# One-expert stages that look up their rows instead of sorting them, narrower expert copies, and other places for the routed look-ups and the semaphores

### Which function is being tuned?

```python
x = x + 0.5 * _L0_ffn_ref(_layernorm(x), ...)   # routed_moe: 32 experts, top 8, at most 256 rows each, plus a shared MLP
x = x + _L0_attn_ref(_layernorm(x), ...)        # gated_attention
x = x + 0.5 * _L0_ffn_ref(_layernorm(x), ...)
x = x + 0.5 * _L1_ffn_ref(_layernorm(x), ...)   # top1_moe
x = x + _L1_attn_ref(_layernorm(x), ...)        # retention
x = x + 0.5 * _L1_ffn_ref(_layernorm(x), ...)

def _L1_ffn_ref(x, router_w, router_b, w1, b1, w2, b2, game_emb):   # H, I, E = 128, 512, 8
    expert_idx = jnp.argmax(jnp.einsum('bsh,he->bse', x, router_w) + router_b, axis=-1)
    out = jnp.zeros_like(x)
    for e in range(E):
        mask = (expert_idx == e)[..., None]
        sel = x + 0.1 * game_emb[e]
        h = jax.nn.gelu(jnp.einsum('bsh,hi->bsi', sel, w1[e]) + b1[e], approximate=False)
        y = jnp.einsum('bsi,ih->bsh', h, w2[e]) + b2[e]
        out = jnp.where(mask, y, out)
    return out
```

### What was edited?

The one-expert stages no longer scatter tokens into slot order. The normalised rows are stored to DRAM in token order. Counts per expert and tile, the padding and each expert's first slot come from small matmuls. Row indices are then looked up three slot tiles at a time, 13 look-ups for 39 tiles: three before the tile loop, ten inside it, each a sequence TensorE, VectorE, TensorE, VectorE. GpSimd gathers each tile's rows by these indices, six tiles ahead, and still scatters each result. The expert's copy is 645 floats wide instead of 1157; TensorE reads the second matrix where it was loaded, at an address from a register that it loads once per tile. The loops are unrolled.

In the routed stages a look-up covers two experts instead of four, and those inside the steps come after the step's second layer instead of before the step. The choice is written contiguously and spread by ScalarE. All stages draw on two standing sets of semaphores, reset by SyncE during another stage; the clearing and the barrier between stages are gone.

```diff
-SLOT_TILES = 40
+SLOT_TILES = 39
+SETS1 = E1 * TILES // P
+LOOK = 3
+LOOKS = SLOT_TILES // LOOK
+XRING = 6
+UP_RING = 3
 EMB_AT = I1 + CH1
-W2_AT = EMB_AT + 1
-B2_AT = W2_AT + CH1 * H
-EXPERT_COLS = B2_AT + H
+B2_AT = EMB_AT + 1
+W2_AT = B2_AT + H
+EXPERT_COLS = W2_AT + CH1 * H
...
+    def next_stage(self):
+        new = [self.m.nc.alloc_semaphore(f"{self.kind}_{name}{len(self.indirect)}") for name in self.from_zero]
+        self.indirect += new
+        self.at.update(zip(self.from_zero, new))
+    def set_to_one(self, engine):
+        for handle in self.handles:
+            engine.sem_inc(handle, ONE)
+    def set_again(self, engine):
+        for handle in self.handles:
+            engine.sem_clear(handle)
+        self.set_to_one(engine)
...
-        SETS_EARLY = 2
-        SETS_BESIDE = {0: (2, 3), 1: (4, 5), 2: (6, 7)}
+        LEAD = 7
+        PAIRS_EARLY = 4
+        PAIRS_BESIDE = {n: range(PAIRS_EARLY * (n + 1), PAIRS_EARLY * (n + 2)) for n in range(3)}
...
                         ALU.mult).then_inc(y_ready, 1)
                     if n + 1 < STEPS0:
                         activated(n + 1)
+                    for q in PAIRS_BESIDE.get(n, ()):
+                        look_up(q)
...
-                for g in range(SETS_EARLY):
-                    look_up(g)
+                for q in range(PAIRS_EARLY):
+                    look_up(q)
...
+                def gather(expert):
+                    step = expert // 2
+                    if expert % 2 == 0:
+                        pool.wait_ge(slots, ONE + step + 1)
                         if step >= RING:
                             pool.wait_ge(gt_summed, ONE + step - RING + 1)
                             pool.wait_ge(weight_ready, ONE + 2 * (step - RING + 1))
                     for k in range(HALVES):
-                        n = GROUP * step + HALVES * expert + k
-                        pool.indirect_dma_start(got[:, u, HALVES * expert + k, :], None, dispatch,
+                        n = HALVES * expert + k
...
+                for expert in range(LEAD):
+                    gather(expert)
+                for expert in range(E0):
+                    step = expert // 2
+                    if expert + LEAD < E0:
+                        gather(expert + LEAD)
+                    if not expert:
+                        pool.wait_ge(sum_cleared, ONE + 32)
...
+                sp.dma_start(experts[:, :, 0:B2_AT], dram["L1_ffn_in"]).then_inc(experts_loaded, 16)
+                sp.dma_start(experts[:, :, B2_AT:W2_AT], dram["L1_ffn_b2"].broadcast_to([P, E1, H])).then_inc(experts_loaded, 16)
+                sp.dma_start(experts[:, :, W2_AT:], dram["L1_ffn_w2"]).then_inc(experts_loaded, 16)
+                if not last:
+                    m.signals["retention"].set_again(sp)
                 for u in range(RING):
...
+                def gather(n):
+                    if n % LOOK == 0:
+                        pool.wait_ge(slots, ONE + n // LOOK + 1)
+                    if n >= XRING:
+                        pool.wait_ge(xst_summed, ONE + n - XRING + 1)
+                    pool.indirect_dma_start(xs[:, n % XRING, :], None, normed,
+                                            bass.IndirectOffsetOnAxis(ap=source[:, n:n + 1], axis=0)
+                                            ).then_inc(gathered[n % XRING], 16)
+                for n in range(XRING):
+                    gather(n)
                 for n in range(SLOT_TILES):
+                    if n and n + XRING - 1 < SLOT_TILES:
+                        gather(n + XRING - 1)
                     if n >= RING - 1:
-                        last = n - RING + 1
-                        pool.wait_ge(returned[last % RING], 16 * (last // RING) + 16)
+                        before = n - RING + 1
+                        pool.wait_ge(returned[before % RING], 16 * (before // RING) + 16)
                         pool.sem_inc(y_free, 1)
                     pool.wait_ge(y_ready, ONE + n + 1)
-                    pool.indirect_dma_start(dram["token_out"], bass.IndirectOffsetOnAxis(ap=number[:, n:n + 1], axis=0),
+                    pool.indirect_dma_start(dram["token_out"], bass.IndirectOffsetOnAxis(ap=target[:, n:n + 1], axis=0),
                                             y[:, n % RING, :], None).then_inc(returned[n % RING], 16)
                 for u in range(RING):
-                    pool.wait_ge(returned[u], 16 * (TURNS + 1))
...
+                def look_up(k):
+                    dve.wait_ge(found_summed, ONE + k + 1)
+                    nc.vector.scalar_tensor_tensor(late[:, k % 2, :], found_bank, -float(LOOK * P * k), slot_number,
+                                                   ALU.add, ALU.is_lt).then_inc(late_ready, 1)
+                    if k + 1 < LOOKS:
+                        reach(k + 1)
+                    dve.wait_ge(index_summed, ONE + k + 1)
+                    at = slice(LOOK * k, LOOK * k + LOOK)
+                    nc.vector.tensor_scalar(source[:, at], index_bank, 1.0, None, ALU.mult)
+                    nc.vector.scalar_tensor_tensor(spare[:, k % 2, :], index_bank, float(TOKENS), m.c("slot_offset")[:, at],
+                                                   ALU.is_ge, ALU.mult).then_inc(spare_ready, 1)
+                    dve.wait_ge(spare_ready, ONE + k + 1)
+                    nc.vector.tensor_tensor(target[:, at], index_bank, spare[:, k % 2, :], ALU.add).then_inc(slots, 1)
+                reach(0)
+                for k in range(LOOKS_EARLY):
+                    look_up(k)
...
+                dve.wait_ge(owner_summed, ONE + 1)
+                nc.vector.tensor_scalar(owner[0:1, :], owner_bank, 1.0, None, ALU.mult).then_inc(owners_ready, 1)
+                dve.wait_ge(owners_ready, ONE + 1)
...
+                def fetch(n):
+                    e = dve.value_load(owner[0:1, n:n + 1], min_val=0, max_val=E1 - 1)
+                    if n >= RING:
+                        dve.wait_ge(up_summed, ONE + n - RING + 1)
+                        dve.wait_ge(act_ready, ONE + n - RING + 1)
+                        dve.wait_ge(y_ready, ONE + n - RING + 1)
+                    nc.vector.tensor_scalar(current[:, n % RING, :], experts[:, e, 0:W2_AT], 1.0, None,
+                                            ALU.mult).then_inc(current_ready, 1)
+                def turn(n):
+                    if n + 3 < SLOT_TILES:
+                        fetch(n + 3)
+                    for k in beside(n):
+                        look_up(k)
                     dve.wait_ge(y_free, ONE + 1 + n)
                     dve.wait_ge(y_summed, ONE + n + 1)
-                    nc.vector.tensor_tensor(y[:, u, :], y_banks[u % 2], current[:, u, B2_AT:], ALU.add).then_inc(y_ready, 1)
+                    nc.vector.tensor_tensor(y[:, n % RING, :], y_banks[n % 2], current[:, n % RING, B2_AT:W2_AT],
+                                            ALU.add).then_inc(y_ready, 1)
...
                 pe.wait_ge(route, ONE + 6)
-                nc.tensor.matmul(rank_bank, m.upper_bf[:], onehot_bf[:].rearrange("p t e -> p (t e)"),
-                                 start=True, stop=True)
-                nc.tensor.matmul(total_bank, m.ones_bf[:], onehot_bf[:].rearrange("p t e -> p (t e)"),
-                                 start=True, stop=True).then_inc(counted, 1)
-                def transpose(n, g, u):
-                    pe.wait_ge(xs_loaded[u % RING], ONE + 16 * (g + u // RING) + 16)
-                    nc.tensor.transpose(xst_banks[u % 2], xs[:, u % RING, 0:H], m.c("identity")).then_inc(xst_summed, 1)
-                def up(n, u):
+                nc.tensor.matmul(total_bank, m.same_chunk_bf[:], tile_count[:], start=True, stop=True).then_inc(totals_summed, 1)
+                pe.wait_ge(route, ONE + 9)
...
+                def look_up(k):
+                    pe.wait_ge(reached_ready, ONE + SETS1 * (k + 1))
+                    pe.wait_ge(slots, ONE + k)
+                    for g in range(SETS1):
+                        nc.tensor.matmul(found_bank, rank_steps[:, g, :], reached[:, k % 2, g, :], start=(g == 0), stop=False)
+                        last = nc.tensor.matmul(found_bank, pad_steps[:, g, :], reached[:, k % 2, g, :], start=False,
+                                                stop=(g == SETS1 - 1))
+                    last.then_inc(found_summed, 1)
+                    pe.wait_ge(late_ready, ONE + k + 1)
+                    for u in range(LOOK):
+                        at = slice(P * u, P * u + P)
+                        nc.tensor.matmul(index_bank[:, u:u + 1], late[:, k % 2, at], m.ones_bf[:, 0:1], start=True, stop=False)
+                        for g in range(SETS1):
+                            last = nc.tensor.matmul(index_bank[:, u:u + 1], reached[:, k % 2, g, at],
+                                                    m.tile_weight_bf[:, g:g + 1], start=False, stop=(g == SETS1 - 1))
+                    last.then_inc(index_summed, 1)
```

(132 more changed lines are left out.)

507 lines of the change are left out of this document (282 added, 225 removed).

### Where does the old version spend its time?

The page is one execution under the profiler, slowest core; times in us unless marked ns, Lnnn a source line. Parts: engine busy times, 40 slices in busy tenths (PEclk is TensorE's granted clock), DMA queues, the critical chain, the costliest instruction groups (busy, mean ns, idle before and its releaser), DMA issues. The chain is left out here.

```text
span 1284.7 us, 24031 instructions
## 1 busy us (share of the span) xinstructions
PE 775.8 (60%) x8372; PEld 623.5 (49%) x8372; DVE 577.3 (45%) x1723; ACT 347.2 (27%) x891; POOL 592.1 (46%) x580
## 2 busy tenths in 40 slices
PE   2456755607779998463676564050699286605893
PEld 2435645504446666362465453050678265605882
DVE  6733322255546665785432221750244456502443
ACT  1111211105823333330121111010455142103552
POOL 0268888830056665004688888107344101073342
PEclk9999977757889999755588777555799788557997
DMA  7843333370000000087233333771111201811115
GB/s 221 204 100 47 46 46 46 42 147 11 1 3 0 0 0 2 0 218 187 39 47 46 47 46 44 204 154 53 52 56 53 80 7 43 188 51 51 57 55 147
DMA packets 126824, 91.28 MB, mean 71 GB/s; under 512 B 18736, under 2 KB 119344, under 8 KB 126128
## 3 DMA queue, kind: packets, MB, share of 16 engines
q1 hardware_dynamic: 97584, 62.21, 19.1%
q0 software_dynamic: 29184, 28.37, 12.6%
HBM read 50.82 MB, written 39.72 MB: 70 GB/s over the span
## 5 line engine op out<-in xcount | busy, mean ns | idle before, releaser
L759 POOL DMA_INDIRECT sum<-s_y,s_index x128 | 204.6, 1599 | 51.0 <-issue 35.1
L736 POOL DMA_INDIRECT s_got<-dispatch,s_index x128 | 127.7, 997 | 51.1 <-issue 37.2
L1403 POOL DMA_INDIRECT token_out<-s_y,s_number x80 | 77.3, 967 | 129.1 <-DVE s_y L1495 129.1
L1596 PE MATMUL banks<-s_xs_t,s_current 128*128 128x128 f32 x640 | 96.1, 297 | 18.0 <-ACT s_xs_t L1524 17.6
L1395 POOL DMA_INDIRECT sorted_in<-s_tokens,s_slot x64 | 62.8, 981 | 85.6 <-DVE s_ended L1465 66.7
L1479 DVE TENSOR_SCALAR s_current<-s_experts 128x1157 f32 x80 | 65.4, 818 | 75.7 <-PE banks L1596 35.1
L1596 PEld LDWEIGHTS banks<-s_xs_t,s_current 128*128 128x128 f32 x640 | 82.2, 201 | 32.7 <-ACT s_xs_t L1524 29.7
L1531 ACT ACTIVATE s_h_t<-banks,s_current 128x128 f32<-128x128 f32 x320 | 90.6, 371 | 4.7 <-PE banks L1596 4.7
L498 DVE TENSOR_TENSOR s_y<-banks,s_weight 128x512 f32<-128x512 f32 x32 | 22.1, 692 | 151.2 <-POOLq L756 131.4
L1609 PE MATMUL banks<-s_current,s_h_t 128*128 128x128 f32 x640 | 84.8, 275 | 2.2 <-DVE s_y L1495 2.2
L1590 PE MATMUL banks<-const,s_xs 128*128 128x128 f32 x80 | 23.3, 291 | 100.6 <-DMA s_xs<-sorted_in 100.1
(11 more groups left out here) (243 smaller groups left out, 1792.1 us busy)
## 6 DMA issues: line engine op xcount, KB each, us to landing
s_experts<-in_L_ffn_experts SPq DMA_DIRECT2D x2, 4116.0 KB, 14.1
sum<-zeros SPq DMA_DIRECT2D x4, 2048.0 KB, 14.0
sorted_in<-s_empty SPq DMA_DIRECT2D x2, 2580.0 KB, 27.7
s_xs<-sorted_in SPq DMA_DIRECT2D x80, 64.5 KB, 1.8
s_gate_up<-in_L_ffn_gate_up SPq DMA_DIRECT2D x2, 2048.0 KB, 9.9
dispatch<-s_xn SPq DMA_DIRECT2D x8, 512.0 KB, 9.4
s_down<-in_L_ffn_down SPq DMA_DIRECT2D x4, 1024.0 KB, 11.5
s_xn<-sum SPq DMA_DIRECT2D x8, 512.0 KB, 6.3
```

The source lines that it names most:

```text
L736: pool.indirect_dma_start(got[:, u, HALVES * expert + k, :], None, dispatch, bass.IndirectOffsetOnAxis(ap=index[:, n:n + 1], axis=0)).then ...
L759: pool.indirect_dma_start(sums[expert], bass.IndirectOffsetOnAxis(ap=index[:, c:c + 1], axis=0), y[:, step % 2, HALVES * expert + k, :], N ...
L1403: pool.indirect_dma_start(dram["token_out"], bass.IndirectOffsetOnAxis(ap=number[:, n:n + 1], axis=0), y[:, n % RING, :], None).then_inc(r ...
L1596: last = nc.tensor.matmul(up_banks[u % RING][:, P * c:P * c + P], current[:, u % RING, P * c:P * c + P], xs_t[:, u % RING, :], start=True, ...
```

### What were the times without the change?

| | |
|---|---|
| median of 3 runs | 1286.08 us (1284.67 to 1287.05) |
| the profiled execution | 1286.49 us, span 1284.7 us |
| busy PE / DVE / ACT / POOL | 775.8 / 577.3 / 347.2 / 592.1 us |
| second one-expert stage | starts at 1085.67 us (the last work of the stage before ends at 1083.44), first scatter 1123.73, first tile's load 1165.78, last result scatter ends near 1266.2 |
| first one-expert stage | starts at 825.9 us, first scatter 863.97, first tile's load 906.29, results loaded back from 1010.04 |
| granted TensorE clock, second one-expert stage | 0.50 from 1086 to 1168, 0.97 from 1168 to 1266 |
| first routed stage | first gather 58.06 us, first accumulating scatter 82.03 us |

### What happened to the run time?

Faster: a run takes 5.8% less time than it did.

The changed kernel takes 1210.7 us (median of 4 runs, 1208.46 to 1212.61) against 1286.54 us before on the same chip: a ratio of 0.9418 (95% interval 0.9403 to 0.9432), 76 us less. The time lies inside the range of 1206 to 1266 us, 4.7 us from its fast end and 24 us faster than the 1235 us forecast.

What follows compares the result with a forecast made beforehand. One-expert stages were taken as bound by 44 us of serial scatters, landing and load, then a 98 us tile loop held mostly by TensorE; routed stages by GpSimd's issue. 1286 - 29 - 16 - 6 = 1235 us, range 1206 to 1266.

Steps and rivals of the forecast that it cites:

- The loop starts 33 us sooner: One-expert stages: scatters removed, look-ups and a gather in their place, so the tile loop starts near 1134, 33 us sooner.
- The loop takes 120 us instead of 98: One-expert tile loop: 39 tiles at 2.55 us plus 21 us for ten look-ups make 120 us instead of 98.
- the register load costs 0.4 us: One-expert tile loop: TensorE gains a register load per tile, exposed for perhaps 0.4 us.
- The net of 13 to 15 us: Per one-expert stage: earlier start less longer loop, put as 33 - 20 = 13 to 15 us, twice: 29.
- The narrower copy is not the limit: One-expert tile loop: the narrower copy takes load off VectorE, which is then not the limit; no gain in us given.
- The gap named: Routed stages: GpSimd idles 6.47 us before its first accumulation; look-ups moved behind the first step close most of it.
- the smaller first look-up: Routed stages: counted with the closed gap as some 8 us saved per stage, 16 in two.
- The stage boundaries: Between stages: each boundary loses about 1 us of its length, 6 us in all.
- The way to the other side: One-expert loops: TensorE's register load drains its queue, 1.5 us or more per tile, time near 1320; slower given 0.06.

### Why was the prediction right, and where it missed?

The main cause of the 76 us is that the sort of the one-expert stages stood on the path by itself. Before, each of these two stages issued 32 scatters of 0.97 + 0.30 us, waited for their landing and for a load, and TensorE stood still for 43.9 us; with 16 of the scatters left out in one stage, the old kernel was 20.4 us faster, 1.27 us each. Now the first tile follows 6.3 us after the first gather. That takes 37.6 us out of each stage; with 3.7 us more ahead of it the tile loop begins 41.2 us sooner, and the longer loop gives 19.2 us back. These two stages account for 43.4 us of 75.8 in the traces, the routed ones for 26.3, the rest for 6. TensorE's clock has no part in it: it was granted 0.97 of full speed in the loop before and after.

**The one-expert stages: mechanism right, gain mis-sized (13 to 15 us each forecast; 20.5 and 23.0 measured).**
- *The loop starts 33 us sooner* was the term that fell short: it is 41.2. Of the 8 us missed, 3.5 lie between the stage's start and the first normalised row, 6.5 us before and 3.0 now. There the forecast did not see a stall: the old stage began with a GpSimd memset of 4.36 us, and a VectorE step of 0.18 us took 3.99 beside it. With such a memset, of a buffer that nobody reads, put back into both stages of the new kernel, the kernel took 7.4 us more. The Trainium skill, "SBUF — State Buffer", on the two separate sides of SBUF, says that VectorE and GpSimd share one pair of ports, which VectorE needs for instructions in a two-port mode or, against a GpSimd instruction that reads SBUF, with two SBUF inputs, and that the instruction that gets the pair holds it to its end. This case's trace agrees: 3.99 us for the single-input step, 0.21 for the two-input steps just ahead, beside a memset that reads nothing. A further 2 us are the routing itself: new steps and first look-up take 10.7 us from the last logits to the first gather, where the old routing took 9.7 to the first scatter, so 1 us more and not 3. The logits end 1.2 us sooner, in 20.7 us instead of 21.9 from the first normalised row; before, TensorE waited 0.84 us for a bias added in between. From the first gather to the loop it is 6.3 us, where the forecast's own figures leave about 7.
- *The loop takes 120 us instead of 98* came out at 117.8, by two errors that cancel. The forecast took 2.55 us per tile, naming GpSimd's gather and scatter (2.54) and TensorE's work with an exposed register load (2.15 + 0.4) side by side, and ten look-ups of 2.1 us. With all look-ups moved out, the loop took 106.3 us and not 99.5: GpSimd issued back to back at 2.61 us per tile, against 2.36 before, and 9.6 us pass from the loop's start to its first result, which the forecast's price per tile left out. Inside the loop the look-ups cost 11.5 us and not 21, 1.15 each. That the register load costs 0.4 us was wrong: TensorE's weight loads behind it idle 1.6 us in 28 tiles, 0.06 us each, and with the second matrix copied again and no load on TensorE the kernel was slower by 10.7 us, not faster by up to 31.
- *The net of 13 to 15 us* does not follow from the forecast's own lengths: 33 sooner less 22 longer is 11, so 22 for both stages and not 29, and the sum would have been 1242 us. The slip went towards the measured time.
- *The narrower copy is not the limit* was put as a remark and gave it no worth. With the wide copy back, and the register load gone with it, the new kernel takes 10.7 us more.

**The routed stages: forecast 8 us each, measured 13.6 and 12.7.** The gap named, GpSimd idle for 6.47 us ahead of its first accumulation, is closed to 0.30. With the look-ups put back ahead of the steps alone it returned at 4.59 us, and the stages took 2.8 and 3.5 us more; most of the rest is put down to GpSimd now gathering two tiles more before it accumulates, which was not tried alone. The term too small was what comes ahead of the first gather. The forecast leaves some 2 us for it beside the gap, through the smaller first look-up; it is 5.1 us. The choice is now written contiguously, 0.42 us instead of 1.27, four times a stage; written strided again, the kernel took 6.1 us more and the first gather came 3.4 us later, which leaves 1.7 us for the look-up. The diff showed this, and the forecast gave it no row. So the two effects that were forecast gave 7.9 us in the first routed stage, close to the 8 forecast; 3.4 more are the choice, and 2.5 the boundary behind the stage, which the forecast counted apart.

**The stage boundaries: forecast 1 us each, 6 in all.** They are worth more than twice that. VectorE's first step of the attention stage, before and after the change:

```profile
293.48 0.21 DVE L207 TENSOR_TENSOR s_ln_mean<-stats 128x32 f32<-128x32 f32 x1 [2.84 <-PEq L157]
```

```profile
278.19 0.22 DVE L265 TENSOR_TENSOR s_ln_mean<-stats 128x32 f32<-128x32 f32 x1 [0.31 <-PEq L439]
```

The idle goes from 2.84 to 0.31 us here. Over the starts of all six stages it goes from 15.1 to 1.9 us, so some 13 us in all, 2.2 on average; most of this is part of the stages' savings above. A little is paid back at the end: from the first store of the output to the end of the span it takes 12.4 us (1196.54 to 1208.9) instead of 10.9 (1273.80 to 1284.7), where all the semaphores are now cleared; that this is the cause was not tried. No run undid the boundaries alone; they are read from the two traces.

**The way to the other side**, a register load that drains TensorE's queue at 1.5 us or more per tile, did not occur.

Put together, every term had the right sign, and the misses in the sizes lay on the side of a larger gain, but for the loop's length, which was nearly right by luck. What is not settled is the attention stage, which took from 253.5 to 257.1 us in the kernels that have it as changed.

### What carries over to other kernels?

In this kernel a phase in which one engine issued DMAs and all others waited was worth its full length, and it paid to hide it even where the same number of issues comes back beside the work: here 37.6 us out, 19.2 back. Price what comes back by the engine that issues it (a gather and a scatter, 2.61 us of GpSimd per tile), not by the engine that was busiest before. Work that had to be added as a chain between engines was cheaper between tiles (1.15 us) than alone (3.17 us), as long as enough of it is done ahead to start the loop. And look at what an idle engine does in the first microseconds of a stage: its memset can hold another engine's shortest step.

### What did the runs show of the hardware that was not expected?

- A GpSimd memset of 128 x 5120 floats (4.4 us) holds a single-input VectorE step of 0.18 us for 3.95 to 3.99 us, and with it the one queued behind, while two-input steps just ahead run in 0.21; the memset wrote a buffer that nothing read.
- The reverse, weaker: with VectorE copies of 1157 floats (778 ns) in the loop GpSimd's gathers took 1095 ns on average, with copies of 645 floats (502 ns) 993 ns; in the first case those beside a copy took 1.17 us, the others 0.97. It is not so for every overlap: in the kernel before, with copies of 1157 floats too, each scatter took 0.97 us though a copy began in its last 0.3 us.
- A register loaded from SBUF by TensorE's sequencer once per tile left its weight loads ahead of the dependent matmuls idle for 1.6 us in 28 tiles.
- Written with a stride, a VectorE comparison of 128 x 256 elements to bf16 took 1.27 us; contiguous, 0.42.
